# A graph kernel on one core: the 0/1 matrix of layer one's segment sums, built by one comparison on VectorE

## The chip, the core and the metric

The kernel runs on one core of one Trainium2 chip. The metric is device time in microseconds (us), the median over runs of the whole program. Lower is better. The engines are named as the profile names them: PE is TensorE, DVE is VectorE, ACT is ScalarE, POOL is GpSimd and SP is SyncE. L515 is line 515 of the kernel before.

## The reference: what is computed

Two graph layers run over 6250 nodes with 256 features, and 200,000 edges sorted by destination. All numbers are 32-bit floats.

```python
# layer one (edge attributes: 96 features; u: 64 features, the same for all nodes)
out1 = segment_sum(edge_attr, dst); cnt = segment_sum(1, dst)
out2 = where(cnt > 0, segment_max(edge_attr, dst), 0); out3 = out1 / max(cnt, 1)
h = relu(concat[x, out1, out2, out3, u] @ W1 + b1) @ W2 + b2 + x
x = layernorm(x + h)
# layer two
agg = segment_sum(x[src] * edge_weight[:, None], dst) + epsilon * x
h = relu(layer_norm(agg @ w1.T + b1) * g1 + beta1)
h = relu(layer_norm(h @ w2.T + b2) * g2 + beta2)
x = layernorm(x + h)
```

## The kernel before

Nodes are cut into 49 blocks of 128, and the edges into 49 steps of 4096 (8 groups of 512, each of 128 partitions by 4 columns, so 32 columns of edges a step). A setup finds the first edge of each node. Then layer one runs 49 steps, and after it layer two runs 49 steps. Both go through `pipelined`: four steps are written out, a loop holds pairs of steps, and the last step follows. In step s a stage works on edges of step s and, two steps behind, on the node block m = s - 2. Each engine has its own program in its own order; they meet only at semaphores.

In a step of layer one:

- **SP** (`load_edges`, L361) loads the destination indices `dst_t` and the edge attributes of the step in two halves, and the block's rows of x.
- **POOL** (`phase1`, L534) casts eight columns of row numbers (L537), issues eight indirect DMAs (L544) that gather attribute rows for the maxima into `ell`, and then calls `distances` (L503) for the next step. The wait on `ell_used` ahead of the cast keeps it at most two steps ahead of the maxima; `ell` has two buffers.
- **The 0/1 matrix** `onehot` (128 partitions, 32 edge columns, 32 places) has a one where an edge's destination, less the base of its group, equals the place. Here it is made in three passes: POOL casts `dst_t` to float (L506), subtracts the base (L508), and subtracts the places (L515); ACT (`window_matrix`, L842) squares the result (L845) and takes relu(1 - square) (L848). There are two buffers.
- **PE** multiplies the matrix by the attributes (`sums`, L601, line L612 in the trace), multiplies the block's rows by W1 (`hidden_of_x`, L635), turns the maxima (L645), spreads the sums over a window of 160 nodes (`turn_sums`, L624), multiplies sums, maxima and means by W1 (`hidden_of_edges`, again L635), and multiplies by W2 (`second`, L667).
- **DVE** computes the means (L1146), the maxima of the step (`maxima`, L1116 to L1136), adds the sums (`add_sums`, L1104), makes the selection matrix of the next step (`selection`, L1079), and then adds x and normalizes (`norm0`, L1163 to L1159). In steps 0 to 3 `add_sums` and `selection` stand ahead of the maxima.
- **ACT** copies the sums out of PSUM (`copy_sums`, L822), copies the maxima (L814), makes the 0/1 matrix of the next step, applies relu (L830), copies `out1` (L808) and stores the block (`store_x1`, L840), which waits for the end of DVE's `norm0`.

Layer two gathers rows of x by 32 indirect DMAs a step (L558) and multiplies them by a weighted 0/1 matrix. DVE already makes that one with a subtraction (L1088), a comparison (L1093) and a product (L1096).

Of the kernel before, what the change touches and what calls it, by code (L numbers as in the profile page):

```python
# [29 lines left out]
P = 128  # L30
# [93 lines left out]
def build(nc, t):  # L124
# [9 lines left out]
    def sem(name):  # L134
        return ctx.enter_context(nc.semaphore(name))

    with ctx:
# [173 lines left out]
        ell_clear = sem("ell_clear")  # L311

        onehot_ready, seg_ps, seg_added = sem("onehot_ready"), sem("seg_ps"), sem("seg_added")
        dst_float, dst_local, select_ready = sem("dst_float"), sem("dst_local"), sem("select_ready")
        dist_ready, dist_squared = sem("dist_ready"), sem("dist_squared")
        sums_copied, sumsT_ps = sem("sums_copied"), sem("sumsT_ps")
        ell_idx_ready, ell_used, max_ready = sem("ell_idx_ready"), sem("ell_used"), sem("max_ready")

# [157 lines left out]
        def _(pool):  # L476
# [20 lines left out]
            def wait_for_bound(sem_, value, last_row):  # L497

                wait(pool, sem_, value)
                pool.reg_alu(bound, bound, last_row, ALU.min)  # L500
                return pool.snap(bound, min_val=0, max_val=last_row)

            def distances(s):  # L503

                wait_for_bound(dst_in[s.par], s.uses * 16 + 16, EP - CHUNK)
                pool.tensor_copy(dloc[:, :], dst_t[s.par][:, :]).then_inc(dst_float, 1)  # L506
                pool.wait_ge(dst_float, s.i + 1)
                pool.tensor_tensor(dloc[:, :].rearrange("p (g c) -> p g c", c=COLS),  # L508
                                   dloc[:, :].rearrange("p (g c) -> p g c", c=COLS),
                                   base_f[:, bass.ds(s.i * GROUPS, GROUPS)].unsqueeze(2)  # L510
                                   .to_broadcast([P, GROUPS, COLS]), ALU.subtract).then_inc(dst_local, 1)
                wait_for_bound(dst_local, s.i + 1, EP - CHUNK)

                wait(pool, seg_ps, (s.i - 1) * 2)
                pool.tensor_tensor(onehot[s.par][:, :, :], dloc[:, :].unsqueeze(2).to_broadcast([P, TILES, WIN]),  # L515
                                   iota_f[:, 0:WIN].unsqueeze(1).to_broadcast([P, TILES, WIN]),
                                   ALU.subtract).then_inc(dist_ready, 1)

                wait_for_bound(dist_ready, s.i + 1, EP - CHUNK)


            for b in range(BLOCKS):
                pool.wait_ge(row_ready, b + 1)
                if b >= FINE_RING:
# [2 lines left out]
                                        bass.IndirectOffsetOnAxis(ap=row_i[:, b:b + 1], axis=0),  # L527
                                        bounds_check=SPLIT - 1, oob_is_err=False
                                        ).then_inc(fine_in[b % FINE_RING], 16)

            pool.wait_ge(tables_ready, 1)
            distances(at(0))

            def phase1(s, m):  # L534

                wait(pool, ell_used, s.i - 1)
                pool.tensor_copy(ell_idx[s.par][:, :], idx_f[:, bass.ds(s.i, 1), :]  # L537
                                 .rearrange("p a j -> p (a j)")).then_inc(ell_idx_ready, 1)
                if s.first() or m is None:

                    pool.wait_ge(ell_clear, s.i + 1)
                last_row = wait_for_bound(ell_idx_ready, s.i + 1, EP - CHUNK)
                for j in range(FULL + 1):
                    pool.indirect_dma_start(ell[s.par][:, j * CHUNK * EF:(j + 1) * CHUNK * EF], None,  # L544
                                            t["attr"], bass.IndirectOffsetOnAxis(
                                                ap=ell_idx[s.par][:, j:j + 1], axis=0),
                                            bounds_check=last_row, oob_is_err=False
                                            ).then_inc(ell_in[s.par], 16)
                if not s.last():
                    distances(s.next())  # L550

            def phase2(s, m):
                pool.wait_ge(edge_in[s.par], s.uses * 48 + 48)
                for g in range(GROUPS):
# [240 lines left out]
        def _(act):  # L795
# [43 lines left out]
                act.wait_ge(x1_ready, m.i + 1)  # L839
                act.dma_start(x1_d[bass.ds(m.i * P, P), :], out_b[m.par][:, :]).then_inc(x1_out[m.par], 16)  # L840

            def window_matrix(s):  # L842

                act.wait_ge(dist_ready, s.i + 1)
                act.activation(onehot[s.par][:, :, :], onehot[s.par][:, :, :], ACT.Square  # L845
                               ).then_inc(dist_squared, 1)
                act.wait_ge(dist_squared, s.i + 1)
                act.activation(onehot[s.par][:, :, :], onehot[s.par][:, :, :], ACT.Relu,  # L848
                               bias=ones[:, 0:1], scale=-1.0).then_inc(onehot_ready, 1)

            def phase1(s, m):
                copy_sums(s)
                if m is not None:
                    maxima_in(m, True)
                    if isinstance(s.i, int) and s.i == 3:
                        store_x1(m.before())
                if not s.last():
                    window_matrix(s.next())
                if m is None and s.i == 1:
                    sums_in(at(0), True)  # L860
                if m is not None:
                    mlp0(m, True)

                    if not m.first():
                        store_x1(m)
# [58 lines left out]
            act.wait_ge(rinvT_ps, 1)  # L924
            act.activation(rinvT, zb[0:BLOCKS, P:2 * P], ACT.Copy).then_inc(rinvT_ready, 1)
            with act.If(is_fast(act)):
                window_matrix(at(0))
                pipelined(act, phase1, each(lambda m: block0(m, True)))
                pipelined(act, phase2, last2)
            with act.Else():  # L930
# [10 lines left out]
        def _(dve):  # L941
# [141 lines left out]
            def weighted_matrix(s):  # L1083
# [14 lines left out]
                   ALU.mult).then_inc(wonehot_ready, 1)  # L1098
                settle()

            def add_sums(s):
                to = out1T[:, bass.ds(window_of(s), WIDE)]
                dve.wait_ge(sumsT_ps, s.i + 1)
                tt(to, to, seg[1][0:EF, 0:WIDE], ALU.add).then_inc(seg_added, 1)  # L1104
                settle()
# [120 lines left out]
            def phase1(s, m):  # L1226
                early = isinstance(s.i, int) and s.i < 4
                if m is not None and not early:
                    mean(m, True)
                if early:  # L1230

                    add_sums(s)
                    selection(s.next(), select_ready)
                    if s.i == 1 or s.i == 2:
                        mean(s.before(), True)
                maxima(s)
                if not early:
                    add_sums(s)

                    if not s.last():  # L1240
                        selection(s.next(), select_ready)
                if m is not None:
                    norm0(m)

# [41 lines left out]

            with dve.If(is_fast(dve)):
                selection(at(0), select_ready)
                dve.memset(out1T[:, :], 0.0)
                settle()  # L1290
                pipelined(dve, phase1, each(last1))
                weighted_matrix(at(0))
                dve.wait_ge(w1_in, 16 * 8)
                pipelined(dve, phase2, last2)
# [81 lines left out]
```

## Time and profile before

| what | value |
|---|---|
| runs (3) | 3142.29, 3143.28, 3147.06 us; median 3143.28 |
| the profiled execution | 3143.11 us, of which the span of instructions is 3141.2 us |
| busy: PE, DVE, ACT, POOL | 2122.2, 1295.7, 415.7, 2353.9 us |
| layer one, first to last step of maxima | L1116 starts 49 times, from 103.5 to 959.7 us |
| layer two, gathers | L558 from 1001.9 to 3092.8 us |

In rows of a timeline the first number is the start in us from the span's start and the second the duration; x2 means that two neighbouring instructions are merged, and the brackets hold the idle time of the engine just before, with what ended it. "issue" is idle time that nothing in the trace explains. In rows of groups the numbers behind the first bar are the busy time in us and the mean of one instruction in ns, and those behind the second the idle time in us ahead of it.

### The profile page before, as it was taken

To read this page: it belongs to the slowest core of one execution; us is meant where nothing else is said; L and a number is where in the kernel's file an instruction comes from. 1 tells how busy PE (TensorE), PEld (TensorE's weight loads), DVE (VectorE), ACT (ScalarE), POOL (GpSimd) and SP (SyncE) were. 2 spreads that over 40 slices of the span, in tenths; PEclk is the share of its full clock that TensorE was granted. 3 is DMA by queue.
4 is the path that set the end of the run, shared out by engine and by line. 5 is a ranking of instruction groups with operands and counts; after the bars stand their busy time and mean duration, and the time that the engine had idled before them with its cause. 6 is when DMAs were issued, how large, how long until landed. Compare 5 with 4: busy or idle time off the path is not lost.

```text
span 3141.2 us, 39011 instructions
## 1 busy us (share of the span) xinstructions
PE 2122.2 (68%) x12518; PEld 1333.5 (42%) x12518; DVE 1295.7 (41%) x2408; ACT 415.7 (13%) x1081; POOL 2353.9 (75%) x2221
## 2 busy tenths in 40 slices
PE   0488898898987566665666666666665666666664
PEld 0478788887876222232222222222322222222222
DVE  6677767777765022233222233222223222233223
ACT  4133332333321000000000000000000000000000
POOL 7777777777773777777777777777777777777773
PEclk9899999999998788888888888887889888888887
DMA  7566766666673333333333333333333333333332
GB/s 224 182 204 206 224 208 206 216 206 221 207 223 92 104 106 105 106 106 106 106 106 102 106 106 107 106 105 105 105 105 105 106 106 102 104 107 106 106 106 49
DMA packets 241502, 424.97 MB, mean 135 GB/s; under 512 B 77516, under 2 KB 172383, under 8 KB 241468
## 3 DMA queue, kind: packets, MB, share of 16 engines
q0 software_dynamic: 109760, 302.51, 33.5%
q1 hardware_dynamic: 117596, 109.21, 11.1%
q10 hardware_dynamic: 14112, 12.85, 1.2%
q8 instruction: 16, 0.26, 0.0%
q14 instruction: 18, 0.15, 0.0%
HBM read 480.05 MB, written 12.87 MB: 157 GB/s over the span
## 4 chain that ended last, share of the span: by engine, by line
POOL 54%; issue 19%; PE 11%; DMA 8%; DVE 5%; POOLq 1%; DVEq 1%; ACT 1%; SPq 0%; ACTq 0%
POOL arena L558 44%; POOL arena L544 8%; DMA arena<-x_d,src_t 4%; PE segB L700 2%; PE segA L700 2%; PE hidA L635 2%; DMA arena<-attr_in,ell_idx 2%; DMA dst_t<-dst_s_in 2%; DVE arena L1121 1%; PE hidB L635 1%; PE zb L667 1%; POOL onehot L515 1%; POOLq L500 1%; DMA aggT<-dst_split_in,aggT 1%; DVE aggT L997 1%
## 5 line engine op out<-in xcount | busy, mean ns | idle before, releaser
L558 POOL DMA_INDIRECT arena<-x_d,src_t x1568 | 1614.4, 1030 | 522.9 <-issue 458.1
L700 PE MATMUL segB<-arena,onehot 128*32 128x256 f32 x1568 | 524.1, 495 | 394.8 <-DMA arena<-x_d,src_t 394.0
L700 PE MATMUL segA<-arena,onehot 128*32 128x256 f32 x1568 | 473.2, 456 | 366.1 <-DMA arena<-x_d,src_t 365.8
L544 POOL DMA_INDIRECT arena<-attr_in,ell_idx x392 | 550.6, 1405 | 151.1 <-issue 109.4
L700 PEld LDWEIGHTS segB<-arena,onehot 128*32 128x32 f32 x1568 | 197.1, 136 | 684.7 <-DMA arena<-x_d,src_t 383.7
L700 PEld LDWEIGHTS segA<-arena,onehot 128*32 128x32 f32 x1568 | 182.1, 126 | 627.1 <-DMA arena<-x_d,src_t 434.5
L1197 DVE TENSOR_TENSOR x2b<-zb,arena 128x256 f32<-128x256 f32 x49 | 20.8, 424 | 802.3 <-PE zb L741 802.3
L798 ACT ACTIVATE std<-mv,eps_col 128x1 f32<-128x1 f32 x196 | 57.7, 295 | 1505.4 <-DVE mv L1152 1505.3
L1121 DVE TENSOR_TENSOR arena<-arena 128x3072 f32<-128x3072 f32 x98 | 250.8, 2559 | 7.3
L667 PE MATMUL zb<-w0b,hT 128*128 128x256 f32 x784 | 180.1, 383 | 7.8 <-ACT hT L830 7.8
L1186 DVE TENSOR_TENSOR z<-hidA,arena 128x512 f32<-128x512 f32 x49 | 33.9, 691 | 318.8 <-PE hidA L727 318.8
L667 PEld LDWEIGHTS zb<-w0b,hT 128*128 128x128 f32 x784 | 146.8, 192 | 26.9 <-ACT hT L830 7.3
L1110 DVE TENSOR_TENSOR aggT<-aggT,wide 128x320 f32 x49 | 23.9, 489 | 220.9 <-PE wide L711 220.9
L624 PE MATMUL segB<-select,z 128*96 128x160 f32 x196 | 45.6, 366 | 100.3 <-issue 50.0
L741 PE MATMUL zb<-arena,hT 128*128 128x256 f32 x392 | 105.1, 414 | 5.9 <-ACT hT L883 5.9
L711 PE MATMUL wide<-select,arena 128*128 128x160 f32 x392 | 87.1, 378 | 23.5 <-ACT arena L878 21.4
L515 POOL TENSOR_TENSOR onehot<-dloc,iota_f 128x1024 f32<-128x1024 f32 x49 | 94.7, 1933 | 10.9 <-POOL dloc L508 10.9
L727 PE MATMUL hidA<-arena,agg_in 128*128 128x512 f32 x196 | 102.2, 645 | 0.9 <-DVE agg_in L1178 0.9
L711 PEld LDWEIGHTS wide<-select,arena 128*128 128x128 f32 x392 | 74.9, 250 | 63.3 <-ACT arena L878 56.8
L635 PE MATMUL hidA<-xT_b,w0x 128*128 128x128 f32 x784 | 100.9, 282 | 0.0
L612 PE MATMUL segA<-arena,onehot 128*32 128x96 f32 x3136 | 78.6, 255 | 27.4 <-ACT onehot L848 27.4
L635 PE MATMUL hidB<-xT_b,w0x 128*128 128x128 f32 x784 | 95.5, 275 | 0.0
(155 smaller groups left out, 2878.5 us busy)
## 6 DMA issues: line engine op xcount, KB each, us to landing
arena<-attr_in SPq DMA_DIRECT2D x98, 768.0 KB, 4.8
arena<-x_d,src_t POOLq DMA_INDIRECT x1568, 2.8
arena<-attr_in,ell_idx POOLq DMA_INDIRECT x392
xT_b<-xT_in SPq DMA_DIRECT2D x49, 128.0 KB
xn_b<-x_in SPq DMA_DIRECT2D x49, 128.0 KB
x_d<-out_b ACTq DMA_DIRECT2D x49, 128.0 KB
xn_b<-x_d SPq DMA_DIRECT2D x49, 128.0 KB, 2.3
y_out_d<-out_b ACTq DMA_DIRECT2D x49, 128.0 KB, 1.8
```

What stands on the lines that cost most here:

```text
L515: pool.tensor_tensor(onehot[s.par][:, :, :], dloc[:, :].unsqueeze(2).to_broadcast([P, TILES, WIN]), iota_f[:, 0:WIN].unsqueeze(1).to_broad ...
L544: pool.indirect_dma_start(ell[s.par][:, j * CHUNK * EF:(j + 1) * CHUNK * EF], None, t["attr"], bass.IndirectOffsetOnAxis(ap=ell_idx[s.par] ...
L558: pool.indirect_dma_start(gath[g][:, c, :], None, x1_d, bass.IndirectOffsetOnAxis(ap=src_t[s.par][:, g * COLS + c:g * COLS + c + 1], axis= ...
L612: mm = pe.matmul(seg[0][g * WIN:(g + 1) * WIN, half * EF:(half + 1) * EF], onehot[s.par][:, half * 16 + g * COLS + c, :], attr[half][:, g ...
L635: mm = pe.matmul(hid[half][:, c * P:(c + 1) * P], w[:, h * P:(h + 1) * P], x, start=(first and c == 0 and n == 0), stop=(last and n == len ...
L667: mm = pe.matmul(zb[:, 0:D], hT[:, c, :], w0b[:, c, :], start=(c == 0), stop=(c == HC0 - 1))
L700: mm = pe.matmul(seg[half][q * WIN:(q + 1) * WIN, 0:D], onehot[s.par][:, g * COLS + c, :], gath[g][:, c, :], start=(c == 0), stop=(c == CO ...
L711: mm = pe.matmul(wide[:, k * WIDE:(k + 1) * WIDE], msg_nat[half][:, k * P:(k + 1) * P], select[s.par][:, half, :], start=(half == 0), stop ...
L727: mm = pe.matmul(hid[0][:, :], agg_in[:, k, :], w1T[:, k, :], start=(k == 0), stop=(k == KC - 1))
L741: mm = pe.matmul(zb[:, 0:D], hT[:, c, :], w2T[:, c, :], start=(c == 0), stop=(c == HC1 - 1))
L798: act.activation(std[:, :], mv[:, 1:2], ACT.Sqrt, bias=eps_col[:, 0:1]).then_inc(want, 1)
L1121: tt(rows[:, :, 0:left * EF], rows[:, :, 0:left * EF], rows[:, :, left * EF:2 * left * EF], ALU.max)
```

## The change

`distances` on POOL and `window_matrix` on ACT are gone, with their semaphores `dst_float`, `dst_local` and `dist_squared`. DVE gets a `window_matrix` of two instructions: it waits for `dst_t`, subtracts the base straight from the integer indices into `dloc` (this counts `dist_ready`, on which SP's reload of `dst_t` waits), drains, waits until the buffer's sums of two steps ago are done, and compares with the places (this counts `onehot_ready`, on which PE's sums wait). It is called right behind each `selection` of layer one, for the next step, and once ahead of the first.

```diff
-            def distances(s):
-                wait_for_bound(dst_in[s.par], s.uses * 16 + 16, EP - CHUNK)
-                pool.tensor_copy(dloc[:, :], dst_t[s.par][:, :]).then_inc(dst_float, 1)
...
-                pool.tensor_tensor(dloc[...], dloc[...], base_f[...], ALU.subtract).then_inc(dst_local, 1)
...
-                wait(pool, seg_ps, (s.i - 1) * 2)
-                pool.tensor_tensor(onehot[s.par][:, :, :], dloc[...], iota_f[...],
-                                   ALU.subtract).then_inc(dist_ready, 1)
-                wait_for_bound(dist_ready, s.i + 1, EP - CHUNK)
-            pool.wait_ge(tables_ready, 1)
-            distances(at(0))
...
-                if not s.last():
-                    distances(s.next())
...
-            def window_matrix(s):
-                act.wait_ge(dist_ready, s.i + 1)
-                act.activation(onehot[s.par][:, :, :], onehot[s.par][:, :, :], ACT.Square)...
-                act.activation(onehot[s.par][:, :, :], onehot[s.par][:, :, :], ACT.Relu,
-                               bias=ones[:, 0:1], scale=-1.0).then_inc(onehot_ready, 1)
...
-                if not s.last():
-                    window_matrix(s.next())
...
+            def window_matrix(s):
+                dve.wait_ge(dst_in[s.par], s.uses * 16 + 16)
+                tt(dloc[...], dst_t[s.par][...], base_f[...], ALU.subtract).then_inc(dist_ready, 1)
+                settle()
+                wait(dve, seg_ps, (s.i - 1) * 2)
+                tt(onehot[s.par][:, :, :], dloc[...], iota_f[...], ALU.is_equal).then_inc(onehot_ready, 1)
...
                     add_sums(s)
                     selection(s.next(), select_ready)
+                    window_matrix(s.next())
...
                         selection(s.next(), select_ready)
+                        window_matrix(s.next())
...
                 selection(at(0), select_ready)
+                window_matrix(at(0))
```

## Rows read from the trace of the kernel before

**Rows 1.** The page: span, chain that ended last by engine, the gathers' group.
```profile
span 3141.2 us, 39011 instructions
...
POOL 54%; issue 19%; PE 11%; DMA 8%; DVE 5%; POOLq 1%; DVEq 1%; ACT 1%; SPq 0%; ACTq 0%
...
L544 POOL DMA_INDIRECT arena<-attr_in,ell_idx x392 | 550.6, 1405 | 151.1 <-issue 109.4 <-POOL ell_idx L537 40.8 <-DMA dst_t<-dst_s_in 0.9
```

**Rows 2.** Stretches: length; busy (count) per engine; PE clock; DMA share, GB/s.
```profile
177.05:959.75 782.70, 689.99 (x7206) 643.65 (x7206) 571.91 (x837) 241.34 (x614) 608.87 (x524) 0.93 0.68 210
1002.00:3141.00 2139.00, 1337.37 (x4410) 602.75 (x4410) 579.35 (x1271) 110.10 (x294) 1614.24 (x1568) 0.83 0.37 103
```

**Rows 3.** Timeline of POOL over one step of layer one.
```profile
600.90 1.01 POOL L544 DMA_INDIRECT arena<-attr_in,ell_idx  x1 [0.31 <-issue]
...
602.78 1.91 POOL L515 TENSOR_TENSOR onehot<-dloc,iota_f 128x1024 f32<-128x1024 f32 x1 [0.23 <-POOL dloc L508]
604.93 0.19 POOL L537 CAST ell_idx<-idx_f 128x8 int32 x1 [0.24 <-POOL onehot L515]
605.97 1.03 POOL L544 DMA_INDIRECT arena<-attr_in,ell_idx  x1 [0.85 <-POOL ell_idx L537]
...
609.94 2.99 POOL L544 DMA_INDIRECT arena<-attr_in,ell_idx  x1 [0.31 <-issue]
613.23 1.53 POOL L544 DMA_INDIRECT arena<-attr_in,ell_idx  x1 [0.30 <-issue]
```

**Rows 4.** Groups of DVE between 177.05 and 959.75 us.
```profile
L1116 DVE TENSOR_TENSOR arena<-arena,tail_cap 128x768 f32<-128x768 f32 x45 | 43.1, 959 | 99.3 <-DMA arena<-attr_in,ell_idx 99.3
...
L1159 DVE TENSOR_SCALAR out_b<-z,mv,rstd 128x256 f32<-128x256 f32 x44 | 32.1, 730 | 3.8
```

**Rows 5.** Timeline of DVE over one step of layer one.
```profile
607.66 0.96 DVE L1116 TENSOR_TENSOR arena<-arena,tail_cap 128x768 f32<-128x768 f32 x1 [2.82 <-DMA arena<-attr_in,ell_idx]
608.69 5.19 DVE L1121 TENSOR_TENSOR arena<-arena 128x3072 f32<-128x3072 f32 x2
613.96 0.96 DVE L1123 TENSOR_TENSOR chunk_max<-arena 128x768 f32<-128x768 f32 x1
...
618.97 0.56 DVE L1079 TENSOR_SCALAR select<-iota_f,place 128x160 f32<-128x160 f32 x2 [0.20 <-issue]
...
619.93 0.42 DVE L1167 TENSOR_TENSOR z<-zb,x2b 128x256 f32<-128x256 f32 x1
...
623.27 1.02 DVE L1116 TENSOR_TENSOR arena<-arena,tail_cap 128x768 f32<-128x768 f32 x1 [0.86 <-DMA arena<-attr_in,ell_idx]
```

**Rows 6.** Timeline of DVE in layer two: subtraction and comparison.
```profile
1513.46 0.41 DVE L1159 TENSOR_SCALAR out_b<-x2b,mv,rstd 128x256 f32<-128x256 f32 x1
1513.79 0.18 DVE L1088 TENSOR_TENSOR dloc<-dst_t,base_f 128x32 f32<-128x32 int32 x1
1514.05 1.23 DVE L1093 TENSOR_TENSOR onehot<-dloc,iota_f 128x1024 f32<-128x1024 f32 x1
```

**Rows 7.** Timeline of PE in layer one, without a wait between.
```profile
205.49 1.53 PE L612 MATMUL segA<-arena,onehot 128*32 128x96 f32 x64
...
220.28 1.53 PE L612 MATMUL segA<-arena,onehot 128*32 128x96 f32 x64
```

**Rows 8.** Stretches of PE: length, busy (count), granted clock, DMA.
```profile
583.79:586.17 2.38, 0.00 (x1) 1.00 0.94 321
587.73:591.14 3.41, 3.41 (x18) 0.50 0.56 159
602.70:604.17 1.47, 0.00 (x1) 1.00 1.07 391
604.17:612.00 7.83, 7.77 (x60) 1.00 0.84 260
```

**Rows 9.** Timeline of DVE at the start of steps 1 and 4.
```profile
123.06 0.33 DVE L1146 TENSOR_TENSOR o3b<-o1b,rinv_b 96x128 f32<-96x128 f32 x1 [8.17 <-ACT o1b L808]
...
177.05 0.96 DVE L1116 TENSOR_TENSOR arena<-arena,tail_cap 128x768 f32<-128x768 f32 x1 [5.97 <-DMA arena<-attr_in,ell_idx]
```

More of the change, by code:

```diff
@@ L313, in build @@
         onehot_ready, seg_ps, seg_added = sem("onehot_ready"), sem("seg_ps"), sem("seg_added")
-        dst_float, dst_local, select_ready = sem("dst_float"), sem("dst_local"), sem("select_ready")
-        dist_ready, dist_squared = sem("dist_ready"), sem("dist_squared")
+        select_ready, dist_ready = sem("select_ready"), sem("dist_ready")
         sums_copied, sumsT_ps = sem("sums_copied"), sem("sumsT_ps")
@@ L501, in wait_for_bound @@
                 return pool.snap(bound, min_val=0, max_val=last_row)
-            def distances(s):
-                wait_for_bound(dst_in[s.par], s.uses * 16 + 16, EP - CHUNK)
-                pool.tensor_copy(dloc[:, :], dst_t[s.par][:, :]).then_inc(dst_float, 1)
[L507 to L512, printed above, removed]
-                wait(pool, seg_ps, (s.i - 1) * 2)
-                pool.tensor_tensor(onehot[s.par][:, :, :], dloc[:, :].unsqueeze(2).to_broadcast([P, TILES, WIN]),
-                                   iota_f[:, 0:WIN].unsqueeze(1).to_broadcast([P, TILES, WIN]),
-                                   ALU.subtract).then_inc(dist_ready, 1)
-                wait_for_bound(dist_ready, s.i + 1, EP - CHUNK)
             for b in range(BLOCKS):
@@ L840, in store_x1 @@
                 act.dma_start(x1_d[bass.ds(m.i * P, P), :], out_b[m.par][:, :]).then_inc(x1_out[m.par], 16)
-            def window_matrix(s):
-                act.wait_ge(dist_ready, s.i + 1)
-                act.activation(onehot[s.par][:, :, :], onehot[s.par][:, :, :], ACT.Square
-                               ).then_inc(dist_squared, 1)
-                act.wait_ge(dist_squared, s.i + 1)
-                act.activation(onehot[s.par][:, :, :], onehot[s.par][:, :, :], ACT.Relu,
-                               bias=ones[:, 0:1], scale=-1.0).then_inc(onehot_ready, 1)
             def phase1(s, m):
@@ L926, in _ @@
             with act.If(is_fast(act)):
-                window_matrix(at(0))
                 pipelined(act, phase1, each(lambda m: block0(m, True)))
@@ L1099, in weighted_matrix @@
                 settle()
+            def window_matrix(s):
+                dve.wait_ge(dst_in[s.par], s.uses * 16 + 16)
+                tt(dloc[:, :].rearrange("p (g c) -> p g c", c=COLS),
+                   dst_t[s.par][:, :].rearrange("p (g c) -> p g c", c=COLS),
+                   base_f[:, bass.ds(s.i * GROUPS, GROUPS)].unsqueeze(2).to_broadcast([P, GROUPS, COLS]),
+                   ALU.subtract).then_inc(dist_ready, 1)
+                settle()
+                wait(dve, seg_ps, (s.i - 1) * 2)
+                tt(onehot[s.par][:, :, :], dloc[:, :].unsqueeze(2).to_broadcast([P, TILES, WIN]),
+                   iota_f[:, 0:WIN].unsqueeze(1).to_broadcast([P, TILES, WIN]), ALU.is_equal).then_inc(onehot_ready, 1)
             def add_sums(s):
```

## Prediction

> **What bounds the kernel now.** I read the page first, for the chain that ended last: 54% of it is POOL and only 5% DVE, and the largest POOL groups are gathers [rows 1]. Then I cut the span at the two layers. Between the fifth and the last step of layer one there are 44 steps in 782.7 us, or 17.79 us a step; layer two takes 2139 us [rows 2]. In layer two POOL issues 1568 gathers one behind the other, and nothing of the change lies there. So only the 17.79 us matter.
>
> The timeline of POOL shows a step as a closed queue: a gather ends at 600.90 + 1.01 = 601.91, `distances` keeps POOL until the cast at 604.93, the first gather of the next step starts at 605.97 [rows 3]. So 3.02 us of a step are the work that goes, and 1.04 us stay. DVE is not last: in 45 steps it waits 99.3 us for gathered rows ahead of the maxima, some 2.2 us a step [rows 4]. In the step shown POOL issues its last gather at 600.90 and DVE starts at 607.66, 6.8 us later [rows 3, 5]. POOL's issue is what comes last, and then the landing.
>
> The same rows show POOL and DVE in each other's way. A gather takes 1.01 us alone, but the one that starts at 609.94, inside the two maxima of L1121 (608.69 to 613.88), takes 2.99, and the next, begun at 613.23, takes 1.53 [rows 3, 5]. A gather that had started ahead of the maxima is not held. The mean gather is 1405 ns [rows 1], so 8 x 0.4 = 3.2 us of each step are such waits. In the other direction L1159 takes 730 ns on average in layer one [rows 4] against 0.41 us for the same size of work in layer two [rows 6].
>
> **What the change removes.** On POOL: a cast, a small subtraction, the large one (1.91 us) and the waits between them, 3.02 us a step. I leave POOL's 1.04 us from cast to first gather as they are. On ACT: two passes over 1024 columns. ACT is busy 241 of 783 us [rows 2], and its next work on the path, the copy of the sums, waits for the end of `norm0` anyhow, so this is worth nothing in the steady steps. On DVE: the hold by L515 goes too.
>
> **What it adds.** DVE runs the pair that layer two already has: from the end of the instruction ahead (1513.87) to the end of the comparison (1515.28) it is 1.41 us [rows 6]. There the operations and shapes are the same. The lower bound is 1.41; the upper 1.41 + 2 x 0.20 = 1.8, if the address of each operand costs a stop like the 0.20 us ahead of the selection [rows 5]. I take 1.45.
>
> DVE's own cycle without any wait: the step from 607.66 to 623.27, less the 0.86 it waited at the end, is 14.75 us [rows 5]; in that step L515 holds no instruction of DVE back by much. With the pair it is 14.75 + 1.45 = 16.2 us.
>
> POOL's own cycle: 17.79 - 3.02 = 14.8 us, plus what the new comparison holds it. A gather starts every 1.01 + 0.30 us [rows 3], so nearly always one start falls into the 1.23 us of the comparison: nothing at the least, 1.23 at the most, 0.6 taken. That is 15.4 us, with bounds of 14.8 and 16.0.
>
> So POOL is no longer last and DVE is. POOL then runs ahead until `ell_used` stops it. Does this loop close in time? The maxima release a buffer 7.3 us into a step (L1123 ends at 614.92) [rows 5]; then 1.04 us, then seven gathers with their gaps (7 x 1.705 = 11.9), then 6.8 us of landing, in all 27.0, and 28 with the comparison's hold. There are two steps for it, 32.4 us. It closes with 4 us to spare.
>
> **What the new order makes PE wait for.** Before, the matrix was ready long ahead of PE. Now it is ready when DVE has done the maxima, the sums and the selection: the selection ends 619.53 - 607.66 = 11.9 us into a step, the comparison 13.3 us into it. PE then needs one pass, from sums to sums 14.79 us without a wait at full clock [rows 7], and I add 0.3 for the handover, so `second` ends 28.4 us into the step counted from the same start. DVE wants it in the next step's `norm0`: L1167 stands 12.3 us into a step [rows 5], 13.7 with the pair, so 29.9 after the start. That is 1.5 us of slack, and PE's next matrix comes at 29.5, 1.1 us after PE is free. PE follows DVE closely but isn't last.
>
> The waits that DVE gets: `dst_t` of the next step, which SP loads a step ahead, and the sums of two steps ago, done a step ago. Queued behind them on DVE is `norm0`, and behind that ACT's store and copy and PE; should `dst_t` be late, all of these are. SP's reload of `dst_t` now waits for DVE's small subtraction and is not later by it.
>
> I take 16.35 us a step: DVE's 16.2 and 0.15 for steps in which PE or a gather is late. 44 x (17.79 - 16.35) = 63 us.
>
> **Start and end.** In step 1 DVE idles 8.17 us for ACT's copy `o1b`, which stands behind ACT's matrix passes, which stand behind POOL, and step 4 waits 5.97 us for its gathers [rows 9]. Ahead of step 4's gathers POOL loses four `distances`, 12 us, and meets four comparisons, 2.4: the steady steps start 9.6 us earlier if nothing else holds. DVE adds five pairs (7 us), less than it idles there. Bounds 0 and 12, taken 9. At the end the last sums come up to 1.4 us later against the maxima, for which I add 1 us. Layer two stays.
>
> **The sum.** 63 + 9 - 1 = 71 us off the profiled execution's 3143.1 us gives 3072; that execution is 0.2 us below the median of the runs, so it needs no shift.
>
> **A rule that speaks against the change.** The rows show gathers held by two-input work on DVE, and the change puts more of it there. The Trainium skill, page "SBUF — State Buffer", section "SBUF: two separate sides", says that DVE work with two SBUF inputs and GpSimd share one port pair as an exclusive lock: whoever starts first keeps it for the whole instruction and the other is blocked. By that rule every gather start that meets the comparison waits for its end, up to 1.23 us a step, and POOL would stand at 16.0 us, still under DVE's 16.2. It would not turn the sum, but leaves 0.2 us between the two engines, which is the next case.
>
> **Rivals.**
> *The gathers stay last.* DVE is now dense, and the held time grows with it: 3.2 x 17.79 / 16.2 = 3.5 us, with 1.23 for the comparison POOL is at 14.8 + 0.3 + 1.2 = 16.3, and if each of the two engines keeps meeting the other at the wrong moment, both wait: I price it at 16.9. Then 44 x 0.89 = 39 us, 6 at the start, less 1: 3099. For it: 45 waits of DVE for gathers now. Against it: the 4 us to spare.
> *Nothing moves, the landing paces.* If the 6.8 us of landing, and not the issue, set the step, POOL's shorter queue only lengthens the landing. Then 0 to 6 us are won: about 3140. Against it: the DMA share is 0.68 [rows 2], and the chain is POOL's.
> *Slower: PE's clock.* After an idle stretch of 2.38 us PE was granted half its clock (1.2 of 2.4 GHz) for 3.41 us; after 1.47 us of idling it kept the full clock [rows 8]. Half clock for 3.4 us costs 1.7 us of work. Today PE idles through it; behind a late matrix it would not. One such stretch in each step makes the pass 14.79 + 0.3 + 1.7 = 16.8; two make it 18.5, beyond 17.79, and the kernel 44 x 0.7 = 31 us slower, less the 9: about 3165. The switch to slower is at a pass of 17.8. The expected idling of 1.1 us a step speaks against it.
> *Better than DVE's sum.* If part of the pair hides under the selection and the waits of `norm0` for ACT: 15.9 us, 3052.
>
> **How the numbers follow.** DVE at 16.2 to 16.6 us a step: 0.60, with a range of 3061 to 3087. Gathers last: 0.22. Nothing moves: 0.06. PE's clock: 0.06, nearly all of it slower. Better: 0.06. The range for 8 in 10 goes from 3052 to 3105, where half clock and no change are left out. About 0.2% (6 us) is what a measurement can tell from no change: faster 0.90, same 0.05, slower 0.05.
>
> **What would show it.** Right: the distance between L1116's starts is 16.2 to 16.5 us; the comparison takes 1.23 us; DVE's wait for gathers almost vanishes; POOL waits for `ell_used`; PE waits for the comparison ahead of the sums, about 1 us; L1159 falls to 0.41. Wrong: DVE still waits over 1 us a step ahead of L1116 (gathers), or ahead of L1167 (PE, with a mean clock under 0.93), or ahead of its new subtraction (`dst_t`).

## The result, and the profile after

The changed kernel takes 3056.25 us (median of 4 runs, 3052.44 to 3060.41) against 3145.17 us for the kernel before (4 runs, 3142.29 to 3151.10). The ratio is 0.9715, with a 95% interval of 0.9695 to 0.9736: about 89 us less, where 71 were forecast. The profiled execution took 3052.44 us and has a span of 3050.6 us, 90.6 us less than the span before.

The page of the changed kernel: span, chain that ended last by engine, and the two groups of gathers.

```profile
span 3050.6 us, 38699 instructions
...
POOL 44%; DVE 19%; issue 16%; PE 8%; DMA 6%; DVEq 4%; POOLq 1%; ACT 1%; ACTq 0%
...
L532 POOL DMA_INDIRECT arena<-x_d,src_t x1568 | 1602.0, 1022 | 532.1 <-issue 454.3
...
L521 POOL DMA_INDIRECT arena<-attr_in,ell_idx x392 | 542.7, 1384 | 151.9 <-issue 109.9
```

DVE's share of the chain has gone from 5% to 19% [rows 1]. The windows of the two layers, cut at the same events as [rows 2]:

```profile
161.70:883.12 721.42, 655.17 (x7238) 609.48 (x7239) 602.34 (x924) 153.27 (x528) 497.26 (x394) 1.00 0.74 228
926.58:3050.60 2124.02, 1344.04 (x4410) 596.98 (x4410) 578.76 (x1272) 110.11 (x294) 1601.95 (x1568) 0.83 0.37 104
```

The 44 steady steps of layer one take 721.4 us, 16.39 us each (17.79 before). PE's clock is now granted in full (1.00 against 0.93), and ACT's busy time has fallen from 241 to 153 us. Layer two is 15 us shorter, though nothing in it was edited.

Where the 90.6 us lie, between the same four events of both traces (start of the fifth and of the last maxima, first gather of layer two, end of the span):

| stretch | before | after | less by | forecast |
|---|---|---|---|---|
| to the fifth maxima | 177.05 | 161.75 | 15.3 | 9 |
| 44 steady steps | 782.70 | 721.37 | 61.3 | 63 |
| last maxima to the first gather of layer two | 42.11 | 43.46 | -1.35 | -1 |
| layer two | 2139.3 | 2124.0 | 15.3 | 0 |

The step before is not a firm number. In the trace of the kernel before a single step is 14.7 to 21.8 us long, and in a second trace of the same kernel (e1 below) 44 steps take 7.6 us less, 17.62 us each:

```profile
178.20:953.27 775.07, 687.05 (x7217) 641.45 (x7218) 570.91 (x836) 240.75 (x612) 604.14 (x523) 0.93 0.69 213
```

By that trace the steady steps gain 53.7 us and not 61.3. The changed kernel's steps are between 16.1 and 16.9 us long, and in three further traces with the same layer one (e7, e11, e12) the 44 take 721.6 to 721.8 us.

One steady step in the timeline of DVE answers to [rows 5]. L1091 is the minimum that opens the maxima, L1041 the selection, L1066 and L1073 the new pair.

```profile
407.85 0.95 DVE L1091 TENSOR_TENSOR arena<-arena,tail_cap 128x768 f32<-128x768 f32 x1
408.87 5.26 DVE L1096 TENSOR_TENSOR arena<-arena 128x3072 f32<-128x3072 f32 x2
...
419.34 0.52 DVE L1041 TENSOR_SCALAR select<-iota_f,place 128x160 f32<-128x160 f32 x2 [0.19 <-issue]
419.78 0.18 DVE L1066 TENSOR_TENSOR dloc<-dst_t,base_f 128x32 f32<-128x32 int32 x1
420.06 1.23 DVE L1073 TENSOR_TENSOR onehot<-dloc,iota_f 128x1024 f32<-128x1024 f32 x1
...
421.69 0.42 DVE L1142 TENSOR_TENSOR z<-zb,x2b 128x256 f32<-128x256 f32 x1
...
423.30 0.16 DVE L1132 RECIPROCAL rstd<-std 128x1 f32<-128x1 f32 x1 [0.43 <-ACT std L772]
...
424.49 0.96 DVE L1091 TENSOR_TENSOR arena<-arena,tail_cap 128x768 f32<-128x768 f32 x1
```

No row of this step shows DVE waiting for gathers or for PE. (At 16.64 us it is one of the longer steps.) POOL in the same step (to be read beside [rows 3]) does wait, and for DVE:

```profile
410.21 2.95 POOL L521 DMA_INDIRECT arena<-attr_in,ell_idx  x1 [0.30 <-issue]
415.34 0.19 POOL L514 CAST ell_idx<-idx_f 128x8 int32 x1 [2.17 <-DVE chunk_max L1098]
416.37 1.40 POOL L521 DMA_INDIRECT arena<-attr_in,ell_idx  x1 [0.84 <-POOL ell_idx L514]
418.07 1.00 POOL L521 DMA_INDIRECT arena<-attr_in,ell_idx  x1 [0.30 <-issue]
...
420.68 1.47 POOL L521 DMA_INDIRECT arena<-attr_in,ell_idx  x1 [0.30 <-issue]
```

The groups of the three engines over all steady steps answer to [rows 4]:

```profile
L1073 DVE TENSOR_TENSOR onehot<-dloc,iota_f 128x1024 f32<-128x1024 f32 x44 | 54.0, 1227 | 5.8 <-issue 3.7
...
L1091 DVE TENSOR_TENSOR arena<-arena,tail_cap 128x768 f32<-128x768 f32 x44 | 41.9, 953 | 0.5 <-DMA arena<-attr_in,ell_idx 0.5
...
L1134 DVE TENSOR_SCALAR out_b<-z,mv,rstd 128x256 f32<-128x256 f32 x44 | 18.2, 414 | 3.8
L1079 DVE TENSOR_TENSOR out1T<-out1T,segB 96x160 f32 x44 | 14.0, 318 | 27.5 <-issue 27.5
...
L514 POOL CAST ell_idx<-idx_f 128x8 int32 (+1 forms) x43 | 12.2, 283 | 77.6 <-DVE chunk_max L1098 77.5
...
L586 PE MATMUL segA<-arena,onehot 128*32 128x96 f32 x2816 | 67.2, 247 | 66.0 <-DVE onehot L1073 66.0
```

DVE's wait for gathers is 0.5 us where it was 99.3, and these 0.5 us stand ahead of the fifth maxima, before the first of the 44 steps. POOL waits 77.5 us for DVE, and PE 66.0 us for the comparison. Both of the other engines have time left over. DVE has not: of the 2.7 us a step in which it idles, 0.43 are a wait for ACT's `std` inside `norm0` (18.9 us in all), and the trace puts hardly any of the rest to another engine.

### The profile page after: what moved, and what is told of

Same layout as the page of the kernel before. It is cut to its first block, busy times and chain, and to the rows that moved or that the text cites. A ratio compares the mean times of both kernels' runs of the same rounds, so it can differ in the third digit from the quotient of the medians.

```text
span 3050.6 us, 38699 instructions
## 1 busy us (share of the span) xinstructions
PE 2087.8 (68%) x12518; PEld 1288.1 (42%) x12518; DVE 1329.4 (44%) x2506; ACT 315.3 (10%) x983; POOL 2215.4 (73%) x2074
## 4 chain that ended last, share of the span: by engine, by line
POOL 44%; DVE 19%; issue 16%; PE 8%; DMA 6%; DVEq 4%; POOLq 1%; ACT 1%; ACTq 0%
POOL arena L532 43%; DVE arena L1096 8%; DMA arena<-x_d,src_t 5%; PE segB L674 3%; DVEq L908 3%; PE segA L674 3%; DVE chunk_max L1098 1%; DVE chunk_max L1105 1%; DVE chunk_max L1100 1%; DVE onehot L1073 1%; DVEq L1036 1%; DVE arena L1091 1%; DMA aggT<-dst_split_in,aggT 1%; DVE stats L1125 1%; POOLq L499 1%
## 5 line engine op out<-in xcount | busy, mean ns | idle before, releaser
L532 POOL DMA_INDIRECT arena<-x_d,src_t x1568 | 1602.0, 1022 | 532.1 <-issue 454.3
L674 PE MATMUL segB<-arena,onehot 128*32 128x256 f32 x1568 | 501.3, 477 | 398.9 <-DMA arena<-x_d,src_t 398.9
L674 PE MATMUL segA<-arena,onehot 128*32 128x256 f32 x1568 | 496.7, 474 | 339.5 <-DMA arena<-x_d,src_t 339.0
L521 POOL DMA_INDIRECT arena<-attr_in,ell_idx x392 | 542.7, 1384 | 151.9 <-issue 109.9
L674 PEld LDWEIGHTS segB<-arena,onehot 128*32 128x32 f32 x1568 | 188.9, 131 | 678.1 <-DMA arena<-x_d,src_t 390.0
L674 PEld LDWEIGHTS segA<-arena,onehot 128*32 128x32 f32 x1568 | 187.2, 130 | 613.8 <-DMA arena<-x_d,src_t 404.7
L701 PE MATMUL hidA<-arena,agg_in 128*128 128x512 f32 x196 | 115.9, 719 | 1.1 <-DVE agg_in L1153 1.1
L586 PEld LDWEIGHTS segA<-arena,onehot 128*32 128x32 f32 x3136 | 67.9, 113 | 115.0 <-issue 82.5
L609 PEld LDWEIGHTS hidA<-xT_b,w0x 128*128 128x128 f32 x784 | 92.3, 193 | 7.0 <-issue 0.3
L715 PEld LDWEIGHTS zb<-arena,hT 128*128 128x128 f32 x392 | 76.1, 205 | 43.7 <-issue 28.5
L685 PE MATMUL wide<-select,arena 128*128 128x160 f32 x392 | 75.1, 340 | 24.1 <-ACT arena L841 22.1
```

The source lines that it names most:

```text
L532: pool.indirect_dma_start(gath[g][:, c, :], None, x1_d, bass.IndirectOffsetOnAxis(ap=src_t[s.par][:, g * COLS + c:g * COLS + c + 1], axis= ...
L586: mm = pe.matmul(seg[0][g * WIN:(g + 1) * WIN, half * EF:(half + 1) * EF], onehot[s.par][:, half * 16 + g * COLS + c, :], attr[half][:, g ...
L609: mm = pe.matmul(hid[half][:, c * P:(c + 1) * P], w[:, h * P:(h + 1) * P], x, start=(first and c == 0 and n == 0), stop=(last and n == len ...
L674: mm = pe.matmul(seg[half][q * WIN:(q + 1) * WIN, 0:D], onehot[s.par][:, g * COLS + c, :], gath[g][:, c, :], start=(c == 0), stop=(c == CO ...
L685: mm = pe.matmul(wide[:, k * WIDE:(k + 1) * WIDE], msg_nat[half][:, k * P:(k + 1) * P], select[s.par][:, half, :], start=(half == 0), stop ...
L701: mm = pe.matmul(hid[0][:, :], agg_in[:, k, :], w1T[:, k, :], start=(k == 0), stop=(k == KC - 1))
```

## The experiments

Step lengths below are the distance between the fifth and the last start of the maxima, by 44. Twelve runs follow, e1 to e4 on one chip, e5 to e8 on a second and e9 to e12 on a third. e1, e3, e4, e6, e7 and e12 ran once; times of one kernel differ by up to 16 us (the kernel before, 3137.3 to 3153.0).

**Is DVE the bound?** Two runs add to and take from its work.

```diff
# e3_compare_twice
+                tt(onehot[s.par][:, :, :], dloc..., iota_f..., ALU.is_equal)
+                settle()
                 tt(onehot[s.par][:, :, :], dloc..., iota_f..., ALU.is_equal).then_inc(onehot_ready, 1)
# e4_no_tail_min
-                tt(tail, tail, tail_cap[:, bass.ds(s.i, 1), :]..., ALU.min)
-                settle()
```

> The changed kernel with the comparison written twice in each step, on the same data. DVE as the bound: each step of layer one takes another 1.23 us and a drain of some 0.03, so 17.65 us a step, and with 49 steps about 60 us more, 3116 us. Rival, the gathers or PE still set the step: the second comparison falls into a wait of DVE and costs under 15 us, 3056 to 3070 us.

> The changed kernel without the minimum with tail_cap ahead of the maxima (the rows behind a node's last edge are then not masked). DVE has 1.03 us less in each step. DVE as the bound: the step falls from 16.4 us until the next engine holds it, which by the prediction is POOL at 15.4 or PE at 15.1, so 15.5 us, 44 x 0.9 = 40 us less and some 4 us at the start, about 3012 us. Rival, another engine is level with DVE already (gathers held by DVE's work, or PE behind a late matrix): the step stays above 16.1 us and the time above 3040 us.

With the second comparison the kernel takes 3111.38 us, the step (943.67 - 164.9) / 44 = 17.70 us: 1.30 more, all of the 1.23 us and its drain. The groups of DVE in the steady steps of that run show both comparisons, and a wait of nothing ahead of the maxima:

```profile
L1073 DVE TENSOR_TENSOR onehot<-dloc,iota_f 128x1024 f32<-128x1024 f32 x44 | 54.0, 1227 | 5.8 <-issue 3.7
L1076 DVE TENSOR_TENSOR onehot<-dloc,iota_f 128x1024 f32<-128x1024 f32 x44 | 53.9, 1226 | 3.3
L1094 DVE TENSOR_TENSOR arena<-arena,tail_cap 128x768 f32<-128x768 f32 x44 | 41.9, 953 | 0.0
```

Without the minimum it takes 3009.13 us, 44 steps in 675.6 us or 15.35 us each: 1.04 less, the whole of the 0.95 us and its drain. The maxima and the sums in that run:

```profile
L1092 DVE TENSOR_TENSOR arena<-arena 128x3072 f32<-128x3072 f32 x88 | 224.7, 2554 | 5.7 <-DMA arena<-attr_in,ell_idx 2.4
...
L586 PE MATMUL segA<-arena,onehot 128*32 128x96 f32 x2816 | 67.2, 247 | 21.0 <-DVE onehot L1073 20.5
```

PE's wait has shrunk from 66.0 to 20.5 us, and DVE begins to wait for gathers (2.4 us). POOL's wait for DVE is nearly used up:

```profile
L521 POOL DMA_INDIRECT arena<-attr_in,ell_idx x349 | 494.3, 1416 | 136.2 <-issue 88.1 <-POOL ell_idx L514 35.3 <-DVE chunk_max L1094 12.8
L514 POOL CAST ell_idx<-idx_f 128x8 int32 (+1 forms) x43 | 37.2, 865 | 0.1
```

(The groups of this run are of 168.0 to 843.6 us, a stretch as long as the 44 steps that starts 5 us later.) So DVE alone sets 16.4 us, both ways and one for one, and the next engine, POOL, stands a little over 1 us a step behind it.

**Which part of the change brings the gain?** One run takes ACT's part alone, with POOL's three passes kept.

```diff
# e6_pool_keeps_distances, against the kernel before
-            (ACT) window_matrix(s): Square, Relu
+            (DVE, behind each selection)
+                dve.wait_ge(dist_ready, s.i + 1)
+                ts(onehot[s.par][:, :, :], onehot[s.par][:, :, :], 0.0, None, ALU.is_equal).then_inc(onehot_ready, 1)
```

> The kernel before with ACT's part of the change alone: POOL still makes its three passes, but ACT's two are gone, and DVE ends the matrix with one comparison of the difference with 0. Theory, POOL's passes set the steady step and ACT's hide: the step stays near 17.8 us, the start gains 2 to 6 us because out1's copy is no longer behind the passes on ACT, and the time is about 3135 to 3141 us. Rival, ACT's passes were part of the loop: the step falls under 17.0 us, 3105 us or less. For the gathers of layer two: about 1009 ns if their length goes with POOL's program, 998 if with ACT's.

It takes 3139.58 us (3144.31 for the kernel before on that chip), 17.74 us a step, between the 17.62 and 17.79 of the two traces of the kernel before, and the fifth maxima start at 175.1 us. DVE waits for gathers as before, if less than its 99.3 us:

```profile
L1109 DVE TENSOR_TENSOR arena<-arena,tail_cap 128x768 f32<-128x768 f32 x44 | 42.1, 956 | 60.8 <-DMA arena<-attr_in,ell_idx 60.3
```

ACT's passes were covered, and DVE's added comparison with 0 (0.69 us) was too. So the steady gain comes from POOL's passes; this is shown by what is left over, as no run takes POOL's passes away alone.

**Where does the start's gain come from?**

```diff
# e2_first_steps_old: old POOL and ACT passes for the matrices of steps 0 to 4
+                if isinstance(s.i, int) and s.i < 4:
+                    distances(s.next())          # POOL; on ACT window_matrix(s.next())
...
                     selection(s.next(), select_ready)
-                    window_matrix(s.next())      # DVE, in steps 0 to 3
```

> The changed kernel, but the matrices of steps 0 to 4 are made the old way (POOL's three passes, ACT's two); all later ones by DVE. Theory: the five matrices are what the start gained 15.4 us by, so the fifth maxima start at about 177 us again instead of 161.7, the steady step stays 16.4 us, and the kernel takes about 3071 us. Rival: the start gained by something else in the setup, and the time stays at 3056 to 3060 us. POOL has tensor operations again at the start, but none in layer two: if they matter for the length of a gather, it is 1009 ns again.

It takes 3080.28 us (4 runs, ratio 0.9803, interval 0.9787 to 0.9820). One row of DVE and the two windows:

```profile
177.72 0.96 DVE L1129 TENSOR_TENSOR arena<-arena,tail_cap 128x768 f32<-128x768 f32 x1 [6.66 <-DMA arena<-attr_in,ell_idx]
```

```profile
177.70:897.10 719.40, 649.92 (x7188) 604.04 (x7188) 602.15 (x924) 151.90 (x522) 530.54 (x392) 0.99 0.74 228
940.56:3083.90 2143.34, 1339.47 (x4410) 600.62 (x4410) 579.97 (x1272) 110.20 (x294) 1618.36 (x1568) 0.83 0.36 103
```

The start is back where it was (177.72 us), and the steady step stays at 16.35 us. So the five matrices are the start's gain. The run is 9 us above its forecast, because layer two went back as well: 2143.3 us against 2124.0 in the profiled execution (3085.81 us, the longest of the four).

**Why is layer two shorter?** The commonest length of a gather there is 1009 ns in the trace before and 998 ns in the trace after.

> The kernel before, unchanged, on the same chip as the three runs below. About 3143 us. It is here for layer two, which came out 15.3 us shorter after the change although nothing in it was edited: an indirect DMA there lasts 1009 ns in the trace of before and 998 ns in the trace after. If that is the chip or the run, the gathers of this kernel and of the three others in this call last the same. If it is the program (POOL without tensor operations), this one shows 1005 to 1009 ns and the runs without POOL's passes in layer one show 994 to 998 ns.

> The changed kernel with one tensor subtraction more in POOL's program, in the branch for inputs that are not sorted, which does not run here. The gathers were 1009 to 1012 ns in the two kernels whose POOL program holds tensor subtractions, from the setup on, ahead of the first of them, and 998 ns in the three without. If it is enough that the program holds one, the gathers are 1009 ns again and the kernel takes about 17 us more, 3073 us. If the operations must run, or it is only where the instructions lie in the program, 998 ns or some third value.

> The changed kernel with one small tensor subtraction on POOL that does run, between the layers; its result is not used. One in a branch that does not run left the gathers at 998 ns. If a subtraction that runs changes POOL from there on, the gathers of layer two are 1009 ns and those of the setup and layer one 998; if it lasts from one execution to the next, all are 1009 ns and the time is about 17 us more, 3073 us. If it is where the instructions lie, or something else of the old program, all stay at 998 ns.

```diff
# e7_dead_subtraction, in the branch that does not run
+                pool.tensor_tensor(dloc..., dloc..., base_f..., ALU.subtract)
# e12_live_subtraction, between the layers
+                pool.tensor_tensor(ones[:, :], ones[:, :], ones[:, :], ALU.subtract)
```

The kernel before, run again, took 3133.84 us, 9 us under its forecast (7.6 of them in the steady steps), and its gathers were long again on a chip on which two kernels without the passes had short ones. The dead and the live subtraction left 998 ns: 3054.66 and 3048.18 us. The gathers' group of the pages of the kernel before, of its second run, of e2 and of e12, in this order:

```profile
L558 POOL DMA_INDIRECT arena<-x_d,src_t x1568 | 1614.4, 1030 | 522.9 <-issue 458.1
```

```profile
L558 POOL DMA_INDIRECT arena<-x_d,src_t x1568 | 1611.7, 1028 | 522.4 <-issue 454.4
```

```profile
L558 POOL DMA_INDIRECT arena<-x_d,src_t x1568 | 1618.4, 1032 | 532.3 <-issue 453.9
```

```profile
L532 POOL DMA_INDIRECT arena<-x_d,src_t x1568 | 1597.8, 1019 | 477.9 <-issue 454.2
```

The commonest length was 1009, 1009, 1012 and 1009 ns in the four runs (before, e1, e2, e6) of three programs whose POOL code holds the old passes, and 998 ns in all others but one; it is the same from the setup on, ahead of the first pass. So it goes with the program and not with the chip or the run. A tensor subtraction that is only present (e7), or one small one that runs between the layers (e12), does not bring it about. The one exception, e9 below, has 1002 ns with the same POOL code as the changed kernel, so POOL's code alone doesn't decide either. What does stays open; where code or data come to lie was not tried.

**Is PE, behind its late matrix, also a bound? And what is an instruction worth that DVE loses?**

```diff
# e5_matrix_first: the pair ahead of the maxima
+                if not early and not s.last():
+                    window_matrix(s.next())
                 maxima(s)
...
                         selection(s.next(), select_ready)
-                        window_matrix(s.next())
# e8_select_on_act: the selection leaves DVE
+                    sel = act.activation(select[s.par][:, half, :], iota_f[:, :], ACT.Square, scale=-1.0,
+                                         bias=place[:, bass.ds(s.i * 2 + half, 1)])
...
+                act.activation(select[s.par][:, :, :], select[s.par][:, :, :], ACT.Relu, bias=ones[:, 0:1], scale=-1.0)
```

> The changed kernel with the subtraction and the comparison moved: from behind the selection to ahead of the maxima, so that PE's matrix of the next step is there some 11 us earlier. DVE as the bound: its work is the same, PE's wait for the comparison (1.3 to 1.7 us a step) goes, nothing else does, and the time stays within 4 us of 3056 us, the step within 0.1 of 16.4. Rival, PE behind a late matrix holds DVE too: the step falls by 0.3 us or more and the time to 3043 us or less.

> The changed kernel with layer one's selection moved from DVE to ACT, as square(place - column) and relu(1 - square), in ACT's 3 us of idle time behind the copy of the maxima. DVE as the bound: DVE loses 0.52 us of work and 0.19 us ahead of it in each step, so 16.4 falls to 15.7 us, 44 x 0.7 = 31 us, and the kernel takes about 3025 us. Rival, gathers or PE are level with DVE: less than 10 us.

e5 takes 3043.11 us (ratio 0.9681, 0.9661 to 0.9700) and 16.24 us a step; PE's wait for the comparison is gone. Its PE group:

```profile
L586 PE MATMUL segA<-arena,onehot 128*32 128x96 f32 x2816 | 67.2, 248 | 0.0
```

The 0.16 us a step (6.9 us in all) lie between the two forecasts. The time is at the rival's bound of 3043, 13 us under 3056.25 but only 6 under the changed kernel's second run (e11, 3049.31). The gain isn't PE's 1.5 us; about 0.12 us a step are in DVE's own idle time ahead of the masking of the maxima (10.8 to 8.2 us in all) and of the addition of the sums (27.5 to 24.9), and in the changed kernel PE's work for both is done some 7 us before them. What shortened that idle time was not tested. The theory stands, but its bounds of 4 us and 0.1 us were too tight.

e8 takes 3043.61 us (ratio 0.9675, 0.9658 to 0.9693), 16.14 us a step: 0.26 less where 0.7 were forecast, 11 us in the steady steps where the rival allowed under 10. DVE lost 0.52 us of work and 0.19 of idle time, but the pair that now stands first behind the addition took back over half of these 0.71 us:

```profile
L1087 DVE TENSOR_TENSOR onehot<-dloc,iota_f 128x1024 f32<-128x1024 f32 x44 | 53.9, 1225 | 10.2 <-issue 10.2
...
L1080 DVE TENSOR_TENSOR dloc<-dst_t,base_f 128x32 f32<-128x32 int32 x44 | 10.2, 231 | 12.8 <-issue 12.8
```

Ahead of the subtraction DVE now idles 12.8 us (0.0 in the changed kernel), ahead of the comparison 10.2 (5.8), and the subtraction takes 231 ns for 183. No other engine is named: it is read as "issue" time of DVE itself, which the two selections had covered. DVE waits for gathers in none of the 44 steps. The fifth maxima also start 8 us later (169.9), with 13.2 us of DVE's waits for gathers in the first steps; the cause was not followed up.

**A better kernel.** If idle time of the kind "issue" is part of DVE's cycle, it can be covered. The largest is ahead of the addition of the sums, where DVE reads the window's address. e9 is e5 with that reading put behind the first long maximum; e10 is e9 with the selection on ACT from step 5 on.

```diff
# e9_window_early
                     tt(rows[:, :, 0:left * EF], ..., ALU.max)
+                    if left == CHUNK // 2 and not early:
+                        window = window_of(s)
                     settle()
...
-                to = out1T[:, bass.ds(window_of(s), WIDE)]
+                to = out1T[:, bass.ds(window_of(s) if window is None else window, WIDE)]
```

> The kernel with the matrix ahead of the maxima (16.24 us a step, 3043 us), and in it the window's address, which DVE reads ahead of the addition of the sums and waits 0.57 us for, is read behind the first of the long maxima instead, so that the 2.6 us of that instruction cover it. DVE as the bound, its own unexplained idle time counting as work: the 0.5 us go, 15.7 us a step and about 3020 us. Rival, the idle time is not the address but the wait for PE's turned sums, or the reading stops DVE in the new place as well: no gain, 3040 us or more.

> The last kernel with the selection on ACT too, but from step 5 on alone, so that the start is not touched. It lost DVE only 0.26 us a step when tried by itself, since the waits ahead of the subtraction and the comparison grew; with the matrix ahead of the maxima these two no longer stand behind the selection, so 0.3 to 0.7 us may go: 15.0 to 15.4 us a step by DVE alone. POOL was forecast at 15.4 and PE at 15.1, so 15.4 us and about 3006 us. Rival, POOL or PE is level already: the time of the last kernel, 3020 us.

> The changed kernel unchanged, on the chip of this call, to compare the two kernels ahead of it with: 3052 to 3058 us, 16.4 us a step, gathers of 998 ns.

e9 takes 3022.48 us (5 runs, ratio 0.9613, 0.9600 to 0.9626), e10 3006.39 (ratio 0.9569, 0.9554 to 0.9585), and the changed kernel on the same chip 3049.31 (0.9705, 0.9690 to 0.9720; 3 us under its forecast): the steps are 15.75, 15.44 and 16.40 us. The groups of e9 (the minimum that opens the maxima, the addition of the sums, POOL's gathers) and of e10 (the minimum, POOL's gathers and cast):

```profile
L1092 DVE TENSOR_TENSOR arena<-arena,tail_cap 128x768 f32<-128x768 f32 x44 | 42.0, 953 | 7.8 <-DMA arena<-attr_in,ell_idx 7.8
...
L1079 DVE TENSOR_TENSOR out1T<-out1T,segB 96x160 f32 x44 | 13.6, 310 | 0.0
```

```profile
L521 POOL DMA_INDIRECT arena<-attr_in,ell_idx x350 | 536.7, 1534 | 136.8 <-issue 92.1 <-POOL ell_idx L514 35.3 <-DVE chunk_max L1101 9.4
```

```profile
L1105 DVE TENSOR_TENSOR arena<-arena,tail_cap 128x768 f32<-128x768 f32 x45 | 42.8, 952 | 10.0 <-DMA arena<-attr_in,ell_idx 10.0
...
L522 POOL DMA_INDIRECT arena<-attr_in,ell_idx x350 | 520.6, 1487 | 137.2 <-issue 89.4 <-POOL ell_idx L515 35.3 <-DVE chunk_max L1114 12.5
L515 POOL CAST ell_idx<-idx_f 128x8 int32 (+1 forms) x43 | 16.7, 389 | 0.4 <-DVE chunk_max L1114 0.3
```

The idle time ahead of the addition is 0.0 in e9, and the new place costs nothing. (The first of the long maxima takes 3.4 us and the second 1.8; 2.6 us is their mean.) In e10 POOL's waits for the maxima have gone from 77.5 us to 0.3 ahead of the cast and 12.5 ahead of gathers, its mean gather is longer (1487 ns for 1384), and DVE waits 10.0 us for gathers: at 15.4 us POOL and DVE are nearly level.

## Why the prediction was right, point by point

The step came out where the sum put it, by the mechanism it named. The total, 3056 us, lies in the range of 3052 to 3105, but under the 3061 to 3087 given for DVE setting the step: the start gained more than its bounds, and layer two gained what nobody forecast.

**The bound moves from POOL to DVE: right.** DVE's wait for gathers almost vanished, POOL waits for `ell_used`, and the time of an instruction added to or taken from DVE comes out one for one (e3, e4).

**DVE's sum, 16.2 us and 0.15: right** (16.39). In the step above the pair takes 419.86 to 421.28, 1.42 us from the end of the selection; over all steps it adds 1.46, against 1.45 taken; the comparison takes 1227 ns; L1134 has fallen from 730 to 414 ns. The rest of DVE's step is 14.94 us, where the one step read for the prediction had 14.75. So the sum was 0.19 short, and the 0.15 kept for late gathers or PE, of which there were none, made up for it: that part is luck. Taking a step that L515 does not hold was the right choice. Two groups of the kernel before, and the first of them after:

```profile
L1146 DVE TENSOR_TENSOR o3b<-o1b,rinv_b 96x128 f32<-96x128 f32 x44 | 25.6, 583 | 4.2 <-issue 4.2
...
L1167 DVE TENSOR_TENSOR z<-zb,x2b 128x256 f32<-128x256 f32 x44 | 18.7, 424 | 8.6 <-PE zb L667 5.8
```

```profile
L1121 DVE TENSOR_TENSOR o3b<-o1b,rinv_b 96x128 f32<-96x128 f32 x44 | 12.5, 284 | 6.2 <-issue 6.2
```

The mean step before, 17.79 us, less 2.12 of waits for gathers (99.3 less the 5.97 of [rows 9], by 44), less 0.13 for PE and 0.62 for L515 (0.32 on L1159, 0.30 on L1146), is 14.92; with 1.46 it is 16.38. With L515's hold left in, the sum would have been 17.0.

**POOL's cycle, 15.4 us: too long by 0.8 for the changed kernel.** It is 16.39 less the wait of 77.5 / 44 = 1.76, so 14.6 us, under the lower bound of 14.8. The hold by the comparison came: in 42 of the 44 steps a gather starts inside it, and what these last beyond 998 ns is 16.7 us, 0.38 a step where 0.6 was taken. But the mean gather didn't get longer (1384 ns, 1405 before [rows 1]), since the holds inside the long maxima fell at the same time, from 125.0 us in the 44 steps to 94.6 (each counted beyond its run's commonest length); all holds together went from 139 to 135 us. The sum had left those of the maxima as they were. Nor is 14.6 us a fixed length. By the same reckoning POOL's own cycle is 15.1 us in e4, 15.5 in e9 and 15.1 in e10, with 139 to 153 us of holds inside the maxima. Where POOL is nearly level with DVE, its cycle is thus about the length forecast.

The gather that starts at 420.68, inside the comparison, takes 1.47 us instead of 1.00 and ends 0.87 us after the comparison does. The Trainium skill, page "SBUF — State Buffer", section "SBUF: two separate sides", has DVE work with two SBUF inputs, and a GpSimd operation that reads SBUF, hold one port pair as an exclusive lock: the one that comes second is blocked for the whole instruction of the first. For a gather that starts inside such work of DVE the trace agrees (420.68, and 2.95 us for the one at 410.21 inside the first of the long maxima). The other way round it doesn't show: 41 of the 44 comparisons begin while a gather is under way, and these take 1226 ns on average, as the comparisons of layer two before do.

**PE's slack, 1.5 us: right; its wait, 1.1: right in kind, 1.5 in size.** Two rows of PE in the step shown above:

```profile
416.49 3.62 PE L641 MATMUL zb<-w0b,hT 128*128 128x256 f32 x16
421.41 1.53 PE L586 MATMUL segA<-arena,onehot 128*32 128x96 f32 x64 [1.30 <-DVE onehot L1073]
```

`second` ends at 420.11 and DVE's L1142 starts at 421.69, 1.58 us later; the wait for the comparison is 66.0 / 44 = 1.50 us a step, as PE's pass takes 16.39 - 1.50 = 14.9 us, where 15.1 in a step of 16.2 had been reckoned. Taking the wait away did not free DVE (e5).

**ACT's passes are worth nothing in the steady steps: right** (e6, 17.74 us with them gone).

**Start, 9 us: too small, 15.3,** which is beyond the upper bound of 12. POOL's casts ahead of steps 0 and 4, before and after:

```profile
83.50 5.64 POOL L537 CAST ell_idx<-idx_f 128x8 int32<-128x8 f32 x1 [6.07 <-DVE idx_f L1052]
...
157.27 0.19 POOL L537 CAST ell_idx<-idx_f 128x8 int32 x1 [0.41 <-POOL onehot L515]
```

```profile
81.25 5.64 POOL L514 CAST ell_idx<-idx_f 128x8 int32<-128x8 f32 x1 [10.39 <-DVE idx_f L1014]
...
143.28 0.20 POOL L514 CAST ell_idx<-idx_f 128x8 int32 x1
```

From cast to cast it is 73.77 us before and 62.03 after: 11.7 us less. The 12 us for four `distances` were right, and of the 2.4 us for comparisons that hold gathers nothing is seen; another 2.25 came ahead of the first cast, which waits for `idx_f` from DVE's setup, and the last 1.3 between the cast and the start of the maxima. (In e11 the same start splits into 12.6, 1.4 and 1.3.) That the old matrices are the cause of it all is shown by e2. ACT's share is at most the 2 us of e6, where the two traces of the kernel before, at 177.05 and 178.2 us, are 1.1 us apart.

**End, 1 us: right** (1.35).

**Layer two stays: wrong by 15 us.** Its gathers' own time fell from 1614.4 to 1602.0 us, 12.4 of the 15.3. It is tied to the program (e1, e2, e6 against the rest), by what is open. The result lies 16 us under the forecast, and the profiled execution 19.6, because of this and the start (15.3 and 6.3 us, against 2 us less in the steps and the end).

**The rivals.** "Gathers last" needed waits of DVE for gathers: 0.5 us. "Nothing moves" fell with the step. PE's clock did not fall: the grant rose to 1.00, 2.4 GHz, with idle stretches of PE like the 1.30 us above, 1.5 us on average, in every step. "Better than DVE's sum" came out in the total alone, by the start and layer two; the step was DVE's sum.

## What to carry to other kernels

When an engine's queue closes a loop, take its passes away and add up the next engine's own instructions, with the idle time that only its own issue explains and without the holds that go with the passes: here this gave the step to 0.2 us. Test it by adding and removing one instruction; if both come out one for one, that engine is the bound, and what is taken from its cycle shortens the step until the next engine is level (here near 15.4 us). What an edit takes from the cycle is to be measured, though: an address reading that was covered gave most of its time (e9), the selection little over a third of its own (e8). Stretches that an edit doesn't touch belong in the comparison of the two traces too: here a sixth of the gain lay there.

## What the runs showed of the hardware that had not been expected

The length of an indirect DMA on POOL depends on the program: 998, 1002, 1009 or 1012 ns for the same instruction, the commonest length from the setup to the end of a run, and the same when the program ran again (before and e1, after and e11). Over 1568 gathers that is up to 20 us (1618.4 in e2, 1597.8 in e12). The cause is open.

An instruction removed from DVE need not give its length back: of the 0.71 us of the two selections and the idle time ahead of them, 0.26 came out as a shorter step (e8); most of the rest went to idle time ahead of the two instructions behind, which the selections seem to have covered. The reading of an address into a register, 0.57 to 0.63 us ahead of an addition, costs nothing behind the start of a maximum of 3.4 us.

A gather that starts inside the comparison or a long maximum of DVE ends 0.87 us after that operation, even where DVE's next two-input operation is already under way. In the 44 steps of the changed kernel this holds for 93 of 114 such starts, which begin 0.3 us or more into the operation and end 0.867 to 0.875 us behind it; the other 21 begin in its first 0.05 us and are not held.
